# Cross-attention and mixture-of-experts kernel: another order of work in the turns that fill the pipeline

### What does this kernel compute?

```
x: (16, 128, 512) f32, ctx: (16, 128, 512) f32
x = x + attention(layernorm(x), ctx)      # 8 heads of 16 channels; q, k, v are projections
                                          # over the 128 channels, q and k get a rotary
                                          # embedding; softmax over 512; output projection
x = x + experts(layernorm(x))             # 2048 tokens of 512, 32 experts, top 8, inner width 192
# rotary: t * cos(pos) + rot(t) * sin(pos)
```

### What does the change do?

The turns before turn 0 get an order of their own on each engine. SyncE loads the first x, the projection weights, the first ctx, the projection bias and the float constants, each group with a semaphore of its own, and the other constants (with ch, which holds the identity) in turn -3. In turns -3 to -1 VectorE makes the whole rotary embedding of batches 0 to 2, sines, sum and low part included, and GpSimd only makes the normalising factors and, in turn -2, stores the padding of the row table. In turn -1 TensorE puts the projections of batch 2 ahead of all maxima, and VectorE that rotary embedding ahead of them, with its low part after the fourth maximum. ScalarE normalises the next x before it makes the high parts. GpSimd takes the exponent -0.5 from a tile of its own, which it fills itself. TensorE makes 12 matmuls of zeros at the start.

```diff
--- before.py
+++ after.py
@@ -95,6 +95,8 @@
     EROWS = TOKENS
     TILES = EROWS // P
     EXTRA = 16
+    FILL = 3
+    WARM = 12
     TABLE_ROWS = E * EROWS + EXTRA * P
     assert EROWS % P == 0 and P & (P - 1) == 0 and (E * TILES) & (E * TILES - 1) == 0 and GROUP + AHEAD <= EXTRA
     assert STEPS % GROUP == 0 and NB % 2 == 0
@@ -139,6 +141,7 @@
         vare = sb("vare", [P, 2], F32)
         rstd = sb("rstd", [P, 2], F32)
         shift = sb("shift", [P, 2], F32)
+        half = sb("half", [P, 1], F32)
         rope_a = sb("rope_a", [P, 2, T], F32)
         rope_b = sb("rope_b", [P, 2, T], F32)
         rope_s = sb("rope_s", [P, 2, T], F32)
@@ -213,7 +216,8 @@
         ps_o = ps[:, 7, :]
 
 
-        consts_in = sem("consts_in")
+        consts_in, proj_in, turn_in = sem("consts_in"), sem("proj_in"), sem("turn_in")
+        half_set = sem("half_set")
         rest_in = sem("rest_in")
         x_loaded = [sem(f"x_loaded{i}") for i in range(2)]
         c_loaded = [sem(f"c_loaded{i}") for i in range(2)]
@@ -364,12 +368,60 @@
 
         @block.sync
         def _(sp):
-            for dst, src in ((cf[:, :], const_f), (ch[:, :, :], const_h), (pw[:, :, :], proj_w), (pb[:, :], proj_b),
-                             (vb[:, :, :], value_b), (ow[:, :, :], out_w), (gw[:, :, :], gate_w)):
-                sp.dma_start(dst, src).then_inc(consts_in, 16)
+            def rest_of_consts():
+                for dst, src in ((ch[:, :, :], const_h), (vb[:, :, :], value_b), (ow[:, :, :], out_w), (gw[:, :, :], gate_w)):
+                    sp.dma_start(dst, src).then_inc(consts_in, 16)
+
+            def load_x(b):
+                need(sp, xn_done, b.count(1, -1))
+                sp.dma_start(x_in[:, b.slot(2), :], of(x, b)).then_inc(x_loaded[b.slot(2)], 16)
+
+            def load_c(b):
+                need(sp, turn_mm, b.count(2, -2))
+                sp.dma_start(c_in[:, b.slot(2), :], of(ctx, b)).then_inc(c_loaded[b.slot(2)], 16)
+
+            def load_c_for_v(b):
+                need(sp, v_mm, b.count(1, -1))
+                sp.dma_start(c_v[:, b.slot(2), :], of(ctx, b)).then_inc(cv_loaded[b.slot(2)], 16)
 
             def turn(it):
                 bi, bl, bq, bp, b1, b2, bo, br = it + 5, it + 4, it + 3, it + 2, it + 1, it, it + -1, it + -2
+                turn_no = it.count(1) if isinstance(it.k, int) else None
+                if turn_no == -5:
+                    load_x(bi)
+                    sp.dma_start(pw[:, :, :], proj_w).then_inc(proj_in, 16)
+                    return
+                if turn_no == -4:
+                    load_c(bl)
+                    sp.dma_start(pb[:, :], proj_b).then_inc(turn_in, 16)
+                    sp.dma_start(cf[:, :], const_f).then_inc(turn_in, 16)
+                    load_x(bi)
+                    return
+                if turn_no == -3:
+                    load_c(bl)
+                    rest_of_consts()
+                    load_x(bi)
+                    store_stack(bq, 0)
+                    store_stack(bq, 1)
+                    return
+                if turn_no == -2:
+                    load_c(bl)
+                    load_c_for_v(bp)
+                    load_x(bi)
+                    load_stack(bp, 0)
+                    store_stack(bq, 0)
+                    store_stack(bq, 1)
+                    return
+                if turn_no == -1:
+                    load_stack(b1, 1)
+                    load_c(bl)
+                    load_c_for_v(bp)
+                    load_x(bi)
+                    load_stack(bp, 0)
+                    store_stack(bq, 0)
+                    store_stack(bq, 1)
+                    store_mrow(b1, 0)
+                    return
                 if isinstance(it.k, int) and it.count(1) in (NB - 2, NB - 1):
 
                     n = it.count(1) - (NB - 2)
@@ -393,13 +445,9 @@
                 if bo.live():
                     rcp_load(bo)
                 if bl.live():
-
-                    need(sp, turn_mm, bl.count(2, -2))
-                    sp.dma_start(c_in[:, bl.slot(2), :], of(ctx, bl)).then_inc(c_loaded[bl.slot(2)], 16)
+                    load_c(bl)
                 if bp.live():
-
-                    need(sp, v_mm, bp.count(1, -1))
-                    sp.dma_start(c_v[:, bp.slot(2), :], of(ctx, bp)).then_inc(cv_loaded[bp.slot(2)], 16)
+                    load_c_for_v(bp)
                 if bp.live():
                     load_stack(bp, 0)
                 if br.live():
@@ -410,9 +458,7 @@
                 if bq.live():
                     store_stack(bq, 0)
                 if bi.live():
-
-                    need(sp, xn_done, bi.count(1, -1))
-                    sp.dma_start(x_in[:, bi.slot(2), :], of(x, bi)).then_inc(x_loaded[bi.slot(2)], 16)
+                    load_x(bi)
                 if bq.live():
                     store_stack(bq, 1)
                 if br.live():
@@ -536,12 +582,11 @@
         @block.gpsimd
         def _(gp):
             sub = lambda o, a, b: nc.gpsimd.tensor_tensor(o, a, b, ALU.subtract)
+            nc.gpsimd.memset(half[:, :], -0.5).then_inc(half_set, 1)
             nc.gpsimd.memset(pad_rows[:, 0:TABLE_ROWS // P * 4], 0).then_inc(pads_set, 1)
             gp.wait_ge(pads_set, 1)
             nc.gpsimd.memset(pad_rows[:, 0:TABLE_ROWS // P * 4].rearrange("p (r f) -> p r f", f=4)[:, :, 1], 2 * TOKENS).then_inc(pads_set, 1)
-            gp.wait_ge(pads_set, 2)
-            gp.dma_start(rows_d.rearrange("(p r) f -> p (r f)", p=P), pad_rows[:, 0:TABLE_ROWS // P * 4]).then_inc(pads_stored, 16)
-            gp.wait_ge(consts_in, 16 * 7)
+            gp.wait_ge(half_set, 1)
 
             def scatter_rows(b, ks):
                 if not b.live():
@@ -564,6 +609,13 @@
                     gp.wait_ge(stat1, bl.count(3, 3))
                     need(gp, xn_done, bl.count(1))
                     normalising(0, rstd1, shift1, bl)
+                if isinstance(it.k, int) and it.count(1) < 0:
+                    if it.count(1) == 1 - FILL:
+                        gp.wait_ge(pads_set, 2)
+                        gp.dma_start(rows_d.rearrange("(p r) f -> p (r f)", p=P), pad_rows[:, 0:TABLE_ROWS // P * 4]).then_inc(pads_stored, 16)
+                    return
+                if isinstance(it.k, int) and it.count(1) == 0:
+                    gp.wait_ge(turn_in, 32)
                 if br.live():
                     gp.wait_ge(x2_hi, br.count(1, 1))
                     need(gp, tok_stored[br.slot(2)], br.rounds(2, 16, 0))
@@ -589,7 +641,7 @@
                 scatter_rows(bs, (6, 7))
 
             def normalising(norm, rstd_done, shift_done, b):
-                nc.gpsimd.tensor_tensor(rstd[:, norm:norm + 1], vare[:, norm:norm + 1], cf[:, HALF:HALF + 1], ALU.pow).then_inc(rstd_done, 1)
+                nc.gpsimd.tensor_tensor(rstd[:, norm:norm + 1], vare[:, norm:norm + 1], half[:, :], ALU.pow).then_inc(rstd_done, 1)
                 gp.wait_ge(rstd_done, b.count(1, 1))
                 apart(gp)
                 nc.gpsimd.tensor_scalar(shift[:, norm:norm + 1], mv[:, norm, 0:1], rstd[:, norm:norm + 1], -1.0, ALU.mult, ALU.mult).then_inc(shift_done, 1)
@@ -607,7 +659,7 @@
 
             def rope_add(b, w):
                 gp.wait_ge(rope_done, b.count(2, w + 1))
-                gp.wait_ge(turned_sin, b.count(2, w + 1))
+                gp.wait_ge(turned_sin, b.count(2, w + 1 - 2 * FILL))
 
                 need(gp, qk_lo, b.count(2, w - 1))
                 nc.gpsimd.tensor_tensor(rope_s[:, w, :], rope_a[:, w, :], rope_b[:, w, :], ALU.add).then_inc(rope_sum, 1)
@@ -747,6 +799,18 @@
                         for i in range(first, first + n):
                             exponential(b2, i)
 
+                if isinstance(it.k, int) and it.count(1) < 0:
+                    if bl.live():
+                        normal_x()
+                    if bq.live():
+                        high_of_qk(bq, 0)
+                        high_of_qk(bq, 1)
+                    if b1.live():
+                        read_v(b1)
+                        max_row(b1, 0)
+                    return
+                if isinstance(it.k, int) and it.count(1) == 0:
+                    act.wait_ge(turn_in, 32)
                 if b2.live():
                     max_row(b2, 1)
                 exponentials(0, 6)
@@ -884,19 +948,21 @@
                 return (V.tensor_scalar(hi, full, scale, None, ALU.mult),
                         lambda: V.scalar_tensor_tensor(lo, full, scale, hi, ALU.mult, ALU.subtract))
 
+            V.memset(rcb[:, :, :], 0.0).then_inc(setup, 1)
             V.memset(v1[:, :, :, :, DH:2 * DH], 1.0).then_inc(setup, 1)
             V.memset(rows[:, :, :, :], 0).then_inc(setup, 1)
             V.memset(zero[:, :], 0.0).then_inc(setup, 1)
-            V.memset(rcb[:, :, :], 0.0).then_inc(setup, 1)
-            dve.wait_ge(consts_in, 16 * 7)
-            V.tensor_copy(ident32[:, :], ident).then_inc(setup, 1)
-            dve.wait_ge(bias_mm, 1)
```

(89 more changed lines are left out.)

### What did one profiled run look like?

One profiled execution on the slowest core, in us unless ns is written; L12 is line 12 of the kernel. 1 busy time (PEld: TensorE's weight loads), 2 busy tenths in 40 slices (PEclk: granted clock), 3 DMA queues, 4 the chain that ended last, 5 costly groups with the idle time before them and its releaser, 6 DMA issues.

```text
span 1213.0 us, 30867 instructions
## 1 busy us (share of the span) xinstructions
PE 1031.6 (85%) x6948; PEld 485.3 (40%) x6949; DVE 719.5 (59%) x1453; ACT 772.3 (64%) x1806; POOL 760.9 (63%) x652
## 2 busy tenths in 40 slices
PE   3588988898888888887109999999999999999996
PEld 1122222222222222221005655566656666566664
DVE  2578887788888798772363444455345554445421
ACT  1268777777777777666115766666666766667665
POOL 4523466565566666444565777777677877777776
PEclk8679998999999999888558999999999999999998
DMA  4323433332333333321126878888878888888774
GB/s 144 110 88 114 134 88 102 115 98 89 110 114 112 95 107 99 116 95 38 37 80 212 183 211 217 214 194 215 209 205 193 209 222 219 213 219 192 163 134 92
DMA packets 89684, 175.89 MB, mean 145 GB/s; under 512 B 24340, under 2 KB 41108, under 8 KB 85414
## 3 DMA queue, kind: packets, MB, share of 16 engines
q0 software_dynamic: 38080, 75.58, 29.2%
q1 hardware_dynamic: 51556, 99.80, 26.0%
q10 hardware_dynamic: 4, 0.02, 0.0%
HBM read 118.78 MB, written 61.65 MB: 149 GB/s over the span
## 4 chain that ended last, share of the span: by engine, by line
PE 43%; DVE 20%; issue 15%; DVEq 6%; ACT 4%; ACTq 3%; POOL 2%; another core or an unknown queue 2%; DMA 1%; POOLq 0%; SPq 0%
PE ps L1420 13%; DVE mx L910 9%; PE ps L1381 7%; PE ps L1392 4%; PE ps L1369 3%; DVEq L351 3%; PE ps L1428 3%; ACTq L351 2%; PE ps L1450 2%; DVE w_lo L1170 2%; PE ps L1446 1%; DVE stat L919 1%; PE ps L1448 1%; PE ps L1449 1%
## 5 line engine op out<-in xcount | busy, mean ns | idle before, releaser
L686 ACT ACTIVATE pr<-ps 128x512 f32<-128x512 f32 x512 | 278.0, 601 | 89.4 <-PE ps L1369 50.1
L910 DVE TENSOR_REDUCE mx<-ps 128x2 f32<-128x1024 f32 x256 | 303.6, 1221 | 41.5 <-PE ps L1392 36.9
L1420 PE MATMUL ps<-w_hi,o_raw 128*128 x1200 | 317.6, 327 | 2.9 <-DVE rope_b L1182 2.6
L660 POOL DMA_INDIRECT out<-v,s_idx x148 | 254.4, 1719 | 96.0 <-issue 47.5
L644 POOL DMA_INDIRECT pr<-normalised_tokens,g_idx x155 | 168.7, 1088 | 57.4 <-issue 25.3
L1420 PE MATMUL ps<-w_lo,o_raw 128*128 x600 | 195.9, 326 | 0.0
L676 ACT ACTIVATE o_raw<-ps 128x1024 f16<-128x1024 f16 (+1 forms) x183 | 175.9, 961 | 3.0 <-PE ps L1381 1.9
L1420 PEld LDWEIGHTS ps<-w_hi,o_raw 128*128 128x128 f16 x1200 | 117.5, 98 | 90.8 <-issue 7.2
L1392 PE MATMUL ps<-stacks 48*128 48x512 f16 x512 | 110.8, 418 | 47.2 <-DVE mx L910 21.9
L1381 PE MATMUL ps<-pr,v 128*32 128x512 f32 x1024 | 149.5, 659 | 0.7 <-ACT pr L686 0.6
L1369 PE MATMUL ps<-stacks 49*128 49x512 f16 x512 | 130.3, 406 | 21.8 <-ACT pr L686 14.3
(11 more groups left out here) (161 smaller groups left out, 1539.7 us busy)
## 6 DMA issues: line engine op xcount, KB each, us to landing
stage<-in_expert_w SPq DMA_DIRECT2D x32, 1280.0 KB
stacks<-qk_parts SPq DMA_DIRECT2D x128, 96.0 KB
w_lo<-in_x SPq DMA_DIRECT2D x32, 256.0 KB, 2.8
w_lo<-in_ctx SPq DMA_DIRECT2D x32, 256.0 KB
qk_parts<-qk SPq DMA_DIRECT2D x32, 256.0 KB
qk_parts<-qk SPq DMA_DIRECT2D x32, 128.0 KB
out<-x SPq DMA_DIRECT2D x16, 256.0 KB
normalised_tokens<-x2s SPq DMA_DIRECT2D x16, 256.0 KB
```

Source lines behind the costliest of these rows:

```text
L660: nc.gpsimd.indirect_dma_start(out_rows, bass.IndirectOffsetOnAxis(s_idx[:, s.slot(4), 0:1], 0), y_sb[:, s.slot(4), :], None, bounds_check ...
L686: nc.scalar.activation(pr[:, n % 8, :], bank(f"s{n}"), ACT.Exp, scale=DH ** -0.5).then_inc(exp_done, 1)
L910: V.tensor_reduce(mx[:, b.slot(2), at:at + 3:2, tile], bank(f"m{n}"), AXX, ALU.max).then_inc(mx_done, 1)
L1420: last = mm(ps[:, s.slot(2), 0:2 * INTER], xt[:, s.slot(2), at:at + P], w[:, cols], start=(m == 0), stop=(m == 3 * KT - 1))
```

### How long did it take before?

| what | value |
|---|---|
| time, median of 3 runs | 1224.9 us (1222.61 to 1226.26) |
| the profiled execution's own time | 1214.76 us |
| span of the profile | 1213.0 us |
| mean granted TensorE clock | 0.925 |
| PE busy | 1031.6 us (85%) |
| ACT busy | 772.3 us (64%) |
| POOL busy | 760.9 us (63%) |
| DVE busy | 719.5 us (59%) |

### Did it help?

Faster: a run takes 1.1% less time than it did.

| | before | after |
|---|---|---|
| median | 1224.56 us (1222.61 to 1226.26, 4 runs) | 1209.24 us (1207.27 to 1214.27, 4 runs) |
| span of the profiled execution | 1213.0 us | 1212.2 us |
| first exponential of the attention starts at | 67.16 us | 51.94 us |

The ratio is 0.9885, with a 95% interval of 0.9855 to 0.9914, so the changed kernel takes 15.3 us less (10.5 to 17.8 us by the interval). The two profiled executions differ by 0.8 us only.

A forecast was written before the change was run, and what follows sets the result against it. The fill was taken to set the gain, with VectorE bounding turn -1: start, rotary turns and turn -1 bring first scores to about 54 us against 66.6, 12.6 us that reach the end, so 1212 us, range 1206 to 1218.

The forecast's parts named there:

- The start: First part of the fill: x issued first arrives at about 3.5 us, projection at about 7; about 7 us gained.
- The turns -3 and -2: Rotary embeddings all on VectorE: 8.5 us a turn against about 13 before, turn -2 ending at about 26.5 us.
- Turn -1: Last fill turn, bounded by VectorE: 19.5 us of maxima plus 7.5 us of rotary work, first scores at about 54 us.
- this payback: Turn -1: rotary work moved from GpSimd to VectorE partly pays back the first two parts' gain; no size given.
- The padding store: In the fill: it now meets the load of the first stacks, which turn -1's rotary work hides; no size given.
- The other side: Turn -1's added VectorE work and late stacks eat all gain: turn 0 near 68 us, 1227 us; no separate chance.

### Why was the prediction right?

The forecast was 1212 us (1206 to 1218), faster by over 0.3% with 0.93. Measured were 1209.24 us against 1224.56, ratio 0.9885 (0.9855 to 0.9914).

**The main cause.** The fill of the pipeline became 15.2 us shorter, and the end moved with it. The first exponential starts at 51.94 us and not at 67.16; in a second pair of profiles, of the same two kernels with a register operation that bounds the values the expert phase waits for, at 50.58 and not at 65.80, again 15.2 us. The median time fell by 15.3 us (10.5 to 17.8 us by the interval), so that the two agree to 0.1 us is partly luck. The forecast reasoned so: nothing of the steady work begins before the first scores, and the turns from there on are unchanged. Eight profiles, of kernels whose first exponential starts between 47.89 and 67.16 us, bear it out. From the first exponential to the last transposition of the maxima they take 477 to 484 us, whatever the fill was. The chain of waits of the kernel after runs through the same operations as before at the end of the fill:

```profile
40.24 2.00 PE ps L1337 x8
42.25 0.56 PE ps L1520 x2
42.81 0.02 issue
42.83 8.02 DVE mx L976 x7
50.85 0.14 issue
50.99 0.37 PE ps L1349
51.36 0.58 PE ps L1497 x2
```

It ends in seven maxima of VectorE in 8.02 us, to the hundredth what it was, only 15.2 us earlier.

Where the 15.2 us arise is seen from the statistics with which VectorE opens each turn. In the kernel before they stood at:

```profile
11.99 0.69 DVE L919 BATCH_NORM_STATS2 stat<-w_lo 128x6 f32<-128x512 f32 x1 [0.33 <-DMA w_lo<-in_x]
...
30.03 0.69 DVE L919 BATCH_NORM_STATS2 stat<-w_lo 128x6 f32<-128x512 f32 x1 [11.66 <-DMA w_lo<-in_x]
...
43.24 0.69 DVE L919 BATCH_NORM_STATS2 stat<-w_lo 128x6 f32<-128x512 f32 x1 [10.63 <-DMA w_lo<-in_x]
```

| | before, us | after, us | earlier by, us |
|---|---|---|---|
| first x read | 10.45 | 3.50 | 6.95 |
| turn -3 opens (second x read) | 11.99 | 9.56 | 2.43 |
| turn -2 opens | 30.03 | 17.42 | 12.61 |
| turn -1 opens | 43.24 | 24.20 | 19.04 |
| first scores | 66.59 | 51.36 | 15.23 |

Turns -3 and -2, with the rotary work on VectorE and each x issued ahead of the stores, are 10.2 and 6.4 us shorter, and turn -1 is 3.8 us longer.

**The start: size about right, cause partly missed.** The forecast was x at 3.5 us, the first projection at 7 and VectorE's first rotary turn from 8.5; the trace has 3.50, 6.87 and 9.56 (8.43 in the pair with bounded waits). VectorE waited for the second x until 9.56 us, 1.1 us longer than forecast, so of the 7 us its first rotary product got 5.2 (10.74 us, and 15.91 before). The forecast put all 7 us down to the order of the loads. With the constants first again and the rest of the change kept, x was read at 8.59 us, not at the 10.45 us of the kernel before, so 5.1 us come from the order. The other 1.9 us I put down to the padding store, which no longer runs beside the first loads (an x took 4.5 us from issue to landing and not 6.6); it was not moved alone. The matmuls of zeros were left out of the sum altogether: they let the first pair of projections run in 1.10 us and not 2.04, and without them the first exponential came 1.7 us later (one run).

**The turns -3 and -2: too long in the sum.** The forecast took 8.5 us a turn on VectorE, 7.1 us of operations and the rest waits, and so the end of turn -2 at 26.5 us. The turns took 7.9 (with 1 us of setup in it) and 6.8 us and ended at 24.20. The operations were sized right (0.69 us a sum or low part, 0.7 forecast); the waits between them were not there, as the six products of the swapped projections show no idle time ahead of them. The two turns took 3.4 us less than the 18 us forecast for them and the setup, and the late second x took 1.1 us of that back. So the first scores came 2.6 us ahead of the forecast 54 us.

**Turn -1: bound and length right, one term missing.** The forecast gave it 27.5 us and named VectorE as its bound; it took 27.2 us, from 24.20 us to the first scores at 51.36. The sum left out 1.7 us in which VectorE waits for TensorE's scores between maxima; its operations took about as much less than the sum, and that the two cancel is luck. Before, the same stretch took 23.4 us (43.24 to 66.59), so the last turn of the fill is 3.8 us longer than it was. The forecast named this payback by the rotary work on VectorE, without a size of its own. With that work given back to GpSimd in this one turn the first exponential started at 47.89 us against 50.58, so 2.7 us of this are the payback of that work. VectorE sheds 4.1 us there; the rest is not saved, because VectorE then waits 1.28 us for TensorE, whose projections stand ahead of the maxima.

**The padding store was hidden, as forecast.** It is issued at 20.03 us, beside the load of the first stacks. TensorE had those at 26.20 us, 6.9 us after their issue began, where the kernel before took 4.0 us (31.19 to 35.18) with no such store beside them; but VectorE was busy with rotary work and took the first maximum at 29.57. Where that work was not on VectorE (the order of loads alone), TensorE had its stacks at 28.74 us and VectorE waited 0.97 us for the first scores.

**The other side.** The way to 1227 us was that extra VectorE work in turn -1 and late stacks eat all of the gain. With the whole change but the constants loaded first as before, the kernel still had a ratio of 0.9929 (0.9902 to 0.9956).

**Neither part is the whole.** The order of loads, with the rotary work left on three engines, gave 0.9949 (0.9923 to 0.9975) and a first exponential 9.8 us earlier; the rotary work on VectorE, with the constants first, gave 8.5 us (both against the kernel before with bounded waits, 65.80 us). These two kernels have the late padding store and the early x of the later turns in common, so the shares add up to more than 15.2 us. What each of those two is worth by itself was not run. These two ratios are to the kernel before without bounded waits; that kernel with bounded waits took 1.0038 (1.0012 to 1.0063).

**What stays open.** The profiled spans, 1213.0 and 1212.2 us, hide the gain. The first was 10 us below the median of its kernel. Where they differ beyond the fill is known (5.6 us in the attention, 4.3 in the handover, 4.6 in the experts, all against the kernel after), and the second pair has these differences the other way (5.2, 0.8 and 12.2 us for it). Why single executions spread so was not settled. In the eight profiles the mean granted clock goes with the span, from 0.933 at 1198.1 us to 0.921 at 1231.5; over the 24 timed runs of the kernel before it does so only loosely (0.929 at 1223.89 us, 0.927 at 1228.46), and which follows from which is not shown.

### What carries over to other kernels?

In a pipelined kernel the fill is serial: most engines have little to do, and the chain of one batch is what counts. Write its order by itself: load what the first chain reads first, keep bulk stores out of the first microseconds, and put a chain that crosses engines on the one engine that does it fastest, until the turn in which that engine has its steady work again. Here that point lay one turn earlier than the change puts it: with the last turn of the fill shared among three engines again, the first exponential started another 2.7 us earlier. Judge such a change by a milestone in the trace, here the first exponential, and by the medians, not by the spans of two profiles.

### What was not expected of the hardware?

**Short VectorE operations beside GpSimd.** In the kernel with the order of loads alone, the rest of VectorE's setup runs beside GpSimd's rotary operations. Its timeline:

```profile
10.93 1.26 POOL L652 TENSOR_TENSOR rope_b<-rope_b,cf 128x512 f32<-128x512 f32 x1
11.03 1.25 DVE L949 CAST ident<-ch 128x128 f32<-128x128 f16 x1
...
12.34 1.26 POOL L666 TENSOR_TENSOR rope_s<-rope_a,rope_b 128x512 f32<-128x512 f32 x1
12.40 1.27 DVE L939 TENSOR_SCALAR gws<-gw 128x128 f16<-128x128 f32 x1
```

In the kernel after, where GpSimd is idle there, the same two are short:

```profile
16.37 0.22 DVE L958 CAST ident<-ch 128x128 f32<-128x128 f16 x1
...
16.71 0.20 DVE L948 TENSOR_SCALAR gws<-gw 128x128 f16<-128x128 f32 x1
```

Operations of 0.22 and 0.20 us took 1.25 and 1.27 us, and each ended within 0.1 us of the end of the GpSimd operation that had begun just before it (12.28 against 12.19 us, 13.67 against 13.60). A third one, with two inputs in SBUF, took 1.26 us at 13.71 us beside GpSimd and 0.29 us at 16.95 in the kernel after, while the statistics at 15.15 us, with one input, took 0.70 us beside GpSimd as they do alone. The Trainium skill says (SBUF — State Buffer, section SBUF: two separate sides) that VectorE and GpSimd share a pair of ports under an "exclusive lock": whichever starts first holds it for the whole instruction, be it a GpSimd operation or one of VectorE in a two-port mode or, against a GpSimd operation that reads SBUF, with two inputs in SBUF. By that rule, the trace agrees; that the first two ran in a two-port mode is not shown. These stalls are no part of the gain: in the kernel before, the same two operations ran at 6.69 and 8.02 us with no GpSimd operation beside them, in 0.23 and 0.20 us.

**A clock row that doesn't show a slow matmul.** The stretches of the kernel without zeros; after busy time and count of each engine come the granted clock, the share of the DMA engines and GB/s:

```profile
0.00:10.00 10.00, 2.97 (x4) 1.45 (x6) 4.55 (x12) 2.11 (x3) 4.43 (x11) 1.00 0.77 254
```

The granted clock reads 1.00, yet the first pair of projections took 2.04 us, while the five pairs from 12.17 to 16.36 us in the same kernel took 1.02 to 1.13 us, as the first ones do behind the zeros (1.02 to 1.10). In the first microseconds the duration of a matmul says more of its rate than this row.
